# Attention scores with 128 stationary queries, and 128 by 128 transposes of the probabilities

## The edit

For units with at least 128 queries in a block, the scores take 128 queries as the stationary operand (32 rows by 128 columns) instead of two halves of 64, with half as many matmuls. Coarse units along rows, with 64 queries, keep theirs. The transposes of the probabilities go 128 by 128 through the full array, instead of as two 64 by 128 halves that land in two banks; the copy then moves them as they stand, and writes without the interleaving.

```diff
             def copy_transposed(u):
...
-                copy(prob_t[:, u % 2, 0:size].rearrange("p (k upper q) -> p upper k q", upper=2, q=HALF),
-                     ps_score[:, 0:2, 0:size // 2].rearrange("p upper (k q) -> p upper k q", q=HALF)).then_inc(s_ptc, 1)
+                copy(prob_t[:, u % 2, 0:size].rearrange("p (b q) -> p b q", q=512), ps_score[:, 0:size // 512]).then_inc(s_ptc, 1)
...
             def scores(u):
...
-                        for upper in (cp,) if g.rows and not g.fine else range(2):
-                            first = g.asked * group + PART * blk + (HALF * upper if g.asked >= PART else 0)
-                            asking, rows = slice(first, first + HALF), slice(HALF * upper, HALF * (upper + 1))
-                            for s in range(CHUNK):
-                                chans = slice(CH * s, CH * (s + 1))
-                                last = mm(ps_score[rows, s, to:to + g.length], q_t[chans, u % 2, asking], z_t[chans, p % 2, keys],
-                                          start=True, stop=True)
+                        first = g.asked * group + PART * blk
+                        asking, rows = slice(first, first + min(g.asked, PART)), slice(0, PART) if g.asked >= PART else slice(HALF * cp, HALF * (cp + 1))
+                        for s in range(CHUNK):
+                            chans = slice(CH * s, CH * (s + 1))
+                            last = mm(ps_score[rows, s, to:to + g.length], q_t[chans, u % 2, asking], z_t[chans, p % 2, keys],
+                                      start=True, stop=True)
...
             def transposed_weights(u):
...
-                    for upper in range(2):
-                        rows = slice(HALF * upper, HALF * (upper + 1))
-                        last = nc.tensor.transpose(ps_score[:, upper, HALF * k:HALF * (k + 1)], prob[rows, u % 2, PART * k:PART * (k + 1)],
-                                                   identity[rows, rows])
+                    last = nc.tensor.transpose(ps_score[:, k // 4, PART * (k % 4):PART * (k % 4 + 1)], prob[:, u % 2, PART * k:PART * (k + 1)], identity)
```

## What the kernel has to compute

```python
def _axial_mhsa(x, p):
    g, b, wq, bq, wk, bk, wv, bv, wp, bp = p
    scale = KD ** (-0.5)
    for axis in (1, 2):
        X = _layernorm(x, g, b)
        B, H, W, _ = X.shape
        Q = (X @ wq + bq).reshape(B, H, W, HEADS, KD)
        K = (X @ wk + bk).reshape(B, H, W, HEADS, KD)
        V = (X @ wv + bv).reshape(B, H, W, HEADS, KD)
        if axis == 1:
            A = jax.nn.softmax(jnp.einsum('bqwnd,bkwnd->bwnqk', Q, K) * scale, axis=-1)
            Y = jnp.einsum('bwnqk,bkwnd->bqwnd', A, V)
        else:
            A = jax.nn.softmax(jnp.einsum('bhqnd,bhknd->bhnqk', Q, K) * scale, axis=-1)
            Y = jnp.einsum('bhnqk,bhknd->bhqnd', A, V)
        x = Y.reshape(B, H, W, HEADS * KD) @ wp + bp
    return x
```

## Where the time went without the edit

| What | Before |
|---|---|
| median of 3 runs | 285.55 us (285.23 to 295.57) |
| profiled execution | 288.58 us, span of its slowest core 286.7 us |
| PE, matmuls | 254.8 us busy (89%) |
| PEld, weight loads | 213.7 us (75%) |
| DVE | 222.4 us (78%) |
| ACT | 187.8 us (66%) |
| POOL | 142.7 us (50%) |
| chain that ended last | PE 80%, issue 5%, ACT 4%, DVE 3% |
| scores L1286, matmul records | 3072, 45.7 us busy, 8.4 us idle before them |
| transposes L1303, records | 672, 31.7 us busy, 5.1 us idle before them |
| DVE maximum L797 and subtraction L799, one of 128x512 | 685 and 692 ns |
| granted TensorE clock, mean of the slowest core | 0.994 |

### One profiled run, no edit

One profiled execution on the slowest core, in us unless ns is written; L12 is line 12 of the kernel. 1 busy time (PEld: TensorE's weight loads), 2 busy tenths in 40 slices (PEclk: granted clock), 3 DMA queues, 4 the chain that ended last, 5 costly groups with the idle time before them and its releaser, 6 DMA issues.

```text
span 286.7 us, 14306 instructions; the slowest of 8 cores (279.5 to 286.7 us)
## 1 busy us (share of the span) xinstructions
PE 254.8 (89%) x6072; PEld 213.7 (75%) x6072; DVE 222.4 (78%) x424; ACT 187.8 (66%) x358; POOL 142.7 (50%) x230
## 2 busy tenths in 40 slices
PE   0697779999999999878999999999989999999884
PEld 0587667777677877767788787878878888878873
DVE  2798999999889979734667878757668799995763
ACT  1943677788977787452757677876567788867221
POOL 6272555656534654460644454657564566543222
PEclk9999999999999999997999999999999999999999
DMA  6980000640101010100101221121211312132214
GB/s 133 206 157 2 5 2 2 123 70 11 18 14 21 16 21 14 21 11 11 17 14 31 43 48 39 41 51 41 52 32 48 80 40 38 27 59 56 39 28 150
DMA packets 36971, 13.14 MB, mean 46 GB/s; under 512 B 32075, under 2 KB 34635, under 8 KB 36908
## 3 DMA queue, kind: packets, MB, share of 16 engines
q1 hardware_dynamic: 36620, 12.19, 21.8%
q10 hardware_dynamic: 288, 0.03, 0.1%
HBM read 6.71 MB, written 4.19 MB: 38 GB/s over the span
## 4 chain that ended last, share of the span: by engine, by line
PE 80%; issue 5%; ACT 4%; DVE 3%; DMA 3%; SPq 2%; POOL 1%; ACTq 0%; POOLq 0%
PE ps_out L1350 18%; PE ps_pair L1257 17%; PE ps_score L1286 15%; PE ps_pair L1332 11%; PE ps_score L1303 10%; PE ps_pair L1241 3%; DMA narrow_in<-in_narrow 2%; PE ps_score L1218 2%; SPq L528 2%; PE ps_score L1420 1%; PE ps_pair L1197 1%; DMA x_rows<-fine_out 1%; DVE prob L799 1%; ACT prob L1087 1%; DVE row_max L797 1%
## 5 line engine op out<-in xcount | busy, mean ns | idle before, releaser
L1350 PE MATMUL ps_out<-w_out,u_t 128*128 128x132 f32 x384 | 63.9, 291 | 1.2 <-ACT u_t L987 0.8
L987 ACT ACTIVATE prob_t<-ps_score 128x1024 f32<-128x1024 f32 (+1 forms) x48 | 44.0, 918 | 27.9 <-PE ps_score L1303 27.8
L797 DVE TENSOR_REDUCE row_max<-ps_score 128x8 f32<-128x512 f32 x72 | 49.3, 685 | 16.5 <-PE ps_score L1286 16.3
L1257 PE MATMUL ps_pair<-z_t,w_score 128*128 128x128 f32 x384 | 57.1, 293 | 1.2 <-ACT z_t L1072 0.6
L1286 PEld LDWEIGHTS ps_score<-z_t,q_t 32*64 32x64 f32 x3072 | 39.3, 131 | 23.4 <-issue 22.7
L1350 PEld LDWEIGHTS ps_out<-w_out,u_t 128*128 128x128 f32 x384 | 50.7, 191 | 5.1 <-ACT u_t L987 1.0
L1286 PE MATMUL ps_score<-z_t,q_t 32*64 32x64 f32 (+1 forms) x3072 | 45.7, 229 | 8.4 <-issue 5.7
L1257 PEld LDWEIGHTS ps_pair<-z_t,w_score 128*128 128x128 f32 x384 | 48.1, 196 | 6.3 <-issue 3.2
L799 DVE TENSOR_TENSOR prob<-ps_score,row_max 128x512 f32<-128x512 f32 x72 | 49.8, 692 | 2.5
L1087 ACT ACTIVATE prob<-prob 128x1024 f32<-128x1024 f32 (+1 forms) x48 | 45.0, 938 | 0.9 <-DVE prob L799 0.8
L987 ACT ACTIVATE u_t<-ps_pair 128x512 f32<-128x512 f32 x48 | 28.7, 597 | 21.7 <-PE ps_pair L1332 21.5
(11 more groups left out here) (107 smaller groups left out, 286.4 us busy)
## 6 DMA issues: line engine op xcount, KB each, us to landing
x_rows<-in_x SPq DMA_DIRECT2D x8, 256.0 KB, 7.3
fine<-out_ring SPq DMA_DIRECT2D x48, 32.0 KB, 2.0
x_in<-fine SPq DMA_DIRECT2D x24, 64.0 KB, 2.4
out<-row_diffs SPq DMA_DIRECT2D x4, 256.0 KB, 2.2
x_rows<-fine_out SPq DMA_DIRECT2D x12, 64.0 KB, 2.7
fine_out<-out_ring SPq DMA_DIRECT2D x44, 16.0 KB, 1.6
coarse_rows<-low SPq DMA_DIRECT2D x4, 128.0 KB, 3.3
x_rows<-high SPq DMA_DIRECT2D x2, 256.0 KB, 5.2
```

Of the source, the lines that this page charges most:

```text
L797: nc.vector.tensor_reduce(most[:, slots], src[:, slots], AX.X, ALU.max).then_inc(s_max, 1)
L987: copy = lambda out, src, scale=1.0: nc.scalar.activation(out, src, ACT.Copy, scale=scale)
L1257: last = mm(out, w_score[:, g.weights, head], tokens, start=True, stop=True)
L1350: last = mm(ps_out[:, head // 2, HEAD_OUT * (head % 2):HEAD_OUT * (head % 2 + 1)], u_t[:, u % 2, PART * head:PART * (head + 1)], w_out[:, ...
```

## Forecast, written ahead of the run

TensorE was taken to bound the kernel; 2.9 us saved in fine units and 1.6 us in coarse column units, less 0.1 us for each of four coarse row units and some waits, gave about 3 us less: 282.8 us, range 278.5 to 288.

## Timing with the edit

Run time went up by 2.3%.

The changed kernel takes 293.12 us (median of 4 runs, 292.87 to 293.35) against 286.56 us for the kernel before beside it: a ratio of 1.0233, 95% interval [1.0198, 1.0269]. It is slower by 6.6 us, outside the forecast range. One execution of the kernel before ran in the slower state that some executions have (295.57 us), and the ratio leaves it out. The spans of its eight cores lie closely together, from 288.3 to 291.1 us; those of the kernel before ran from 279.5 to 286.7 us. TensorE's granted clock is not the cause: a core that had 1.000 throughout took 290.2 us with the change, and cores with 0.999 and 1.000 took 279.7 and 279.5 us before it.

The account below looks back on a forecast made before the run.

Parts of the forecast that it names:

- TensorE bounds the kernel, its groups follow each other without a gap: Row-attention stretch: TensorE's groups run gapless from 234.27 to 237.90 us, so each group is costed by its slot.
- 32 records on four tiles need 0.43 us of array time, so the scores shrink by 0.24 us: Score group with 128 queries stationary: 0.66 us estimated instead of 0.90 us, 0.24 us less per unit.
- The coarse column units: Eight units that lose half their score records with short keys: about 0.2 us less each, 1.6 us together.
- Eight transposes at 0.11 to 0.13 us each, 0.24 to 0.40 us more: Probability transposes: eight of 128 columns replace 16 records in a 0.64 us slot, taking 0.88 to 1.04 us.
- The switch of tiling saved on either side of them is 0.10 us each: Output products around the half-array transposes: about 0.10 us above their stream rate on either side, which goes away.
- part of the drain would become a wait: Copy between transposes and next scores: stays at 1.03 us, so part of the saved drain turns into a wait.
- the net of 0.04 us of TensorE's time: Fine units, scores, transposes and switch together: 0.04 to 0.20 us less in each of 36, say 0.08, 2.9 us.
- The way to the slower side: Transposes at 0.14 us lengthen the chain scores, maximum, transposes, copy: 0.15 us more per unit, 291 us; slower by over 2%: 0.15.

## Afterwards

### Why the prediction was wrong

The forecast was 282.8 us, within 278.5 to 288 us and 3 us faster; the measured time is 293.12 us, 6.6 us slower.

**The main cause.** ScalarE's copy of the transposed probabilities, 1.02 us, stands between the transposes and the next scores, because both use the same PSUM banks. It closes a loop: transposes, copy, scores, transposes. From the scores back to the transposes there are two ways, which in a row unit of the changed kernel are equally long to about 0.02 us (2.71 us): TensorE's scores, queries, tokens and first outputs, and, once the scores are done, VectorE's maximum and subtraction. Where the unit has no tokens, TensorE is ready 0.2 us sooner and waits for VectorE. The change lengthened two links, the transposes by 0.33 us and the scores by 0.22 us, and gave back 0.10 us for a switch of tiling that went away. The loop had 0.08 us to spare, since the kernel before stood in another one, through ScalarE's copy of the attended values and GpSimd. So the row unit went from 4.66 to 5.02 us. TensorE now waits 0.21 us for the copy in each steady unit, 6.6 us in all on the slowest core. With only half of the transposes copied, the changed kernel lost this wait and took 285.89 us, 2.6% of the time of the kernel before less than with the whole copy. The same cut in the kernel before gave 0.5%.

**"TensorE bounds the kernel, its groups follow each other without a gap": this step failed first.** In the kernel before, the scores started 0.15 us after the end of the copy, exactly as where the profile does name a wait, and the token transposes 0.05 us after GpSimd. Gaps of 0.1 us lay under the latency of the last records. With half of the copy cut away, the row unit of the kernel before stayed at 4.66 us, although its scores then started 0.10 us sooner. So the sum of TensorE's slots was not what set the unit, and it could not price a change to the loop through the copy.

**"32 records on four tiles need 0.43 us of array time, so the scores shrink by 0.24 us": wrong in sign, and the largest error of the sum.** The group grew by 0.22 us, from 0.90 to 1.12 us. The sum had the streaming of 64 key columns and left out the loading of the stationary operand. A load of 32 by 128 follows the last one after 26 ns, a load of 32 by 64 after 10 ns on eight tiles. Cut to 64 stationary columns on the same four tiles, which leaves half of the scores out, the step is 15 ns, the group 0.69 us, and the kernel 280.43 us. With 32 keys instead of 64 the wide group still takes 1.09 us, so streaming is not the limit. The Trainium skill, "TensorE: Matmul & The Clock Gate", section "LDWEIGHTS (loading the stationary operand)", says that a load takes the number of its columns divided by 1.2 in ns, whatever the rows. For 128 columns on four row groups, if these load side by side, that is an estimate of 107 / 4 = 27 ns a load; the 26 ns of this trace agree. For 64 columns the same working gives an estimate of 53 / 4 = 13 ns, and the trace has 15 ns. The coarse column units, which were to save 0.2 us each, went the same way: their score group grew from 0.86 to 1.09 us, and the stretch with them from 38.3 to 38.9 us.

**"Eight transposes at 0.11 to 0.13 us each, 0.24 to 0.40 us more": right.** They span 1.04 us, (1.04 - 0.28) / 7 = 0.109 us from one to the next, and their slot grew by 0.24 us, from 0.64 to 0.88 us.

**"The switch of tiling saved on either side of them is 0.10 us each": right in size, wrong in worth.** The slot of the first outputs went from 0.55 to 0.45 us and that of the second from 0.65 to 0.54 us. Only the first lies on the loop. The second stands beside the copy, so its 0.11 us turned into waiting. The prediction did say that part of the drain would become a wait, and sized it far too small: the loop sees the whole span of the transposes, +0.33 us, and not the net of 0.04 us of TensorE's time.

**The way to the slower side was named** as the chain of scores, maximum, transposes and copy, at 291 us, with a chance of 0.15. That chain did come to set the unit: in fine column units without token transposes TensorE was ready 0.2 us sooner and still started the transposes 0.10 us after VectorE's subtraction, and in row units the chain is as long as TensorE's own way. The condition named for it, transposes of 0.14 us each, did not occur; transposes of 0.11 us and the longer scores were enough.

**An effect left out of the sum worked the other way.** 36 fine units at 0.36 us would be 13 us, and 6.6 us were lost. With the wide scores alone, the unit grew from 4.66 to 4.79 us and the kernel stayed at 287.31 us against 287.12 us. In the kernel before, TensorE stopped at score records, mostly in the middle of a group with nothing in it to wait for, for up to 1.7 us at a time and 5.7 us in all on the slowest core. With half as many score records these gaps vanished on all eight cores. With the full-array transposes alone they stayed (up to 3.4 us), and that kernel took 289.84 us. Its stops of over 0.3 us stand before the same four matmul records of the program on every core that has them. The first three of these lie 124 matmul records, 124 loads and 7 or 8 other instructions apart. Each such stop ended 1.1 to 1.6 us after a packet of the instruction queue. The Trainium skill, "Runtime: NRT & Kernel Launch", section "Instruction fetch mechanics", says that instructions are refilled in 16 KiB blocks of 256. These traces agree with that: the packets have 16384 bytes, the spacing is about 256 instructions, and the profile counts 49 packets and 0.80 MB before and 35 packets and 0.57 MB after. So the stops are late refills by all that the traces show; no run changed the refills alone. Early on, waits for VectorE in the kernel before also took up part of a longer loop: a unit around 50 us, where the transposes started 0.10 us after VectorE's subtraction, took 4.97 us before and 5.03 us after.

### What to carry to other kernels

Look for a hand-over of constant length before calling an engine the bound: if a group starts 0.15 us after the end of the copy that it needs, both where the profile names a wait and where it does not, TensorE waits for the copy in both places. Then add up every loop that closes through a shared buffer, and see by how much the longest leads: here a loop with 0.08 us to spare took the lead as soon as either half of the change lengthened it. When small matmuls are merged into a wider stationary operand, count the columns to be loaded for each row group and not only the columns that stream; here halving the matmuls made the group longer. Shorten what lies on the longest loop, and let what is beside it be.

### What was not expected of the hardware

- Halving the number of score matmuls, with the same multiplications, took their group from 0.90 to 1.12 us: the load step went from 10 ns (32 by 64, eight tiles) to 26 ns (32 by 128, four tiles), and was 15 ns for 32 by 64 on four tiles.
- TensorE stood still for up to 1.8 us in the middle of a group without a wait in it, only in the kernels with 64 records to a score group, always at the same records of the program and until 1.1 to 1.6 us after a 16384-byte packet of the instruction queue had ended (stops of over 0.3 us). The cores of one execution differ in it (1.1 to 5.7 us in the kernel before). In the kernels without it the cores' spans lie within 1.5 to 3.3 us of each other, with it within 5.0 to 7.2 us.
- The length of a hand-over is constant: TensorE's matmuls started 0.15 us after the end of ScalarE's copy, and the transposes 0.10 us after VectorE's subtraction where TensorE had been ready 0.2 us sooner.
- Between half-array transposes and full-array products a slot is about 0.1 us longer than between full-array groups, on either side.
